# Where a fused attention block splits its weights, and in which order it projects and evacuates the context

## Chip, cores and metric

One core of one Trainium2 chip. The metric is device time in microseconds (us) of one launch, the median of several runs. TensorE, VectorE, ScalarE, GpSimd and SyncE are called PE, DVE, ACT, POOL and SP, as in the profile; PEld is PE's weight load.

## What is computed

One block over 8 batches of 64 tokens of width 512: an attention block (self-attention, cross-attention to a context of 1601 tokens, a feed-forward layer, a layer norm behind each), then a delta-rule attention with a moving average, then a mixture of 8 experts. The change lies in the first third, the attention block, cut here to what matters:

```
x  = input_tensor
sa = mha(x, x, x, Wq1, Wk1, Wv1, bv1, causal=True)
x  = layernorm(sa + input_tensor, g1, be1)
k  = einsum('btd,hde->bhte', encoder_output, Wk2)     # 8 x 1601 context rows
v  = einsum('btd,hde->bhte', encoder_output, Wv2) + bv2
ca = softmax(q k^T * scale) v                         # 16 heads of 32
x  = layernorm(x + ca, g2, be2)
ffn = relu(x @ Wf1 + bf1) @ Wf2 + bf2
```

## The kernel before

Every engine has one instruction list, written out by hand, and the engines meet at semaphores. An engine works its list strictly in order.

**Splits.** An accurate fp32 product is made of three fp32r products: an operand is split into a high part (ACT rounds it) and a low part (DVE or POOL subtracts the high part), and high x high, high x low and low x high are summed in PSUM. `high_weights(act, m)` and `low_weights(eng, m)` split the cross-attention weights, m = 0 for keys and m = 1 for values: one instruction each over 128 x 3584 elements (L693, L698). `act_cast` and `pool_low` split one of seven pieces of the context, 128 x 768 elements (L659, L677).

**Self stage (0 to 105 us).** `dve_self` masks and shifts the scores of four token tiles (`shifted(t)`), divides the outputs (`normalised(t)`), adds the residual and applies a layer norm. The norm of a tile needs POOL: DVE writes mean and variance, POOL's `norm_rstd` makes 1/sqrt (L180, L181), and DVE's last step (L193) waits for it. PE transposes the four normed tiles (L472) and then makes the queries of the cross-attention (L480), which need all four. In `pool_self` the seven `pool_low` of the first context half stand between the four `norm_rstd(pool, link, 1, t)`.

**Cross stage (105 to 880 us).** The context of a batch is worked in two halves, 16 halves s in all. Keys and values of a half come from seven block products P1 to P7 in place of eight, so a half has 14 key jobs (a product, a half u of its columns) and 14 value jobs (a product; unit "a" is two token tiles, "b" one). Odd halves have 65 tokens more, whose values come from two `rest` jobs, R0 (6 matmuls) and R1 (18 matmuls). A job goes to one of two PSUM banks, `ring[0]` or `ring[1]`, waits until the bank's last job was copied out (`pe_bank_copied`), and is then copied by ACT or, where it is added to an earlier product, by DVE (`job_evacuated`; P1, P5 and P3 are DVE's).

The attention itself runs in 64 rounds n, eight to a batch, four heads each: scores, maximum (DVE), exponential (ACT), transposes of the probabilities (`pe_turn_probs`), outputs. `spread` deals the jobs of a half over the three or four slots between the steps of four rounds, by an estimate of each job's time. In the first round after a batch (n = 8, 16, ..., 56) DVE also joins the two halves of the batch before: `dve_join_factors` is a chain of seven small instructions (L1070 to L1074), `dve_join_scale` one more (L1081).

Of the kernel before, what the change touches and what calls it, by code (L numbers as in the profile page):

```python
# [16 lines left out]
ALU = mybir.AluOpType  # L17
# [25 lines left out]
def build(nc, a, out):  # L43
# [168 lines left out]
    def pool_self(pool, link):  # L212
        link(pool.memset(ident[:, :], 0.0))
        pool.affine_select(out=ident[:, :], in_=ident[:, :], compare_op=ALU.not_equal, fill=1.0, base=0,
                           pattern=[[-1, P]], channel_multiplier=1).then_inc(sem("ident_ready"), 1)
        link(pool.memset(mhalf[:, :], -0.5))
        for t in range(NT):
            norm_rstd(pool, link, 0, t)
        link(pool.memset(mask[:, :, :], 0.0))
        for i, half in enumerate((slice(0, S), slice(S, P))):  # L220
            pool.affine_select(out=mask[half, :, :], in_=mask[half, :, :], compare_op=ALU.is_ge, fill=MASKED, base=0,
                               pattern=[[0, NC], [-1, S]], channel_multiplier=1).then_inc(sem("mask_ready"), 1)
            pool.wait_ge(sem("mask_ready"), i + 1)
        for i, v_ in enumerate((v_self, v_swap)):
            pool.memset(v_[:, :, :, E:E + 1], 1.0).then_inc(sem("ones_ready"), 1)
            pool.wait_ge(sem("ones_ready"), i + 1)
        link(pool.memset(ones[:, :], 1.0))
        pool_weight_sums(pool, link, 0)
        pool_weight_sums(pool, link, 1)
        pool_sums(pool, link, 0)  # L230
        for t in range(NT):
            for i in ((P2, P1), (P6, P7, P4), (P5, P3), ())[t]:
                pool_low(pool, 0, i)
            norm_rstd(pool, link, 1, t)

    def values_copies(eng, copy, t):

# [6 lines left out]
    def dve_self(dve, link):  # L244
# [23 lines left out]
        for c in (0, 1):  # L268
            dve.wait_ge(sem("self_proj_done"), NC + c + 1)
            dve.tensor_copy(kT_self[:, c, :], bank[c]).then_inc(sem("self_qk_copied"), 1)  # L270
        low_weights(dve, 0)

        nmax16 = nmax[:, :, :].rearrange("p a b -> p (a b)")

# [16 lines left out]
        values_copies(dve, dve.tensor_copy, 0)  # L291
        shifted(1)
        values_copies(dve, dve.tensor_copy, 2)

        def normalised(t):
            dve.wait_ge(sem("outputs_done"), 2 * (t + 1))
# [17 lines left out]
        for c in (0, 1):  # L314
            dve.wait_ge(sem("turned"), 2)
            dve.tensor_copy(nT[:, c, :], bank[c]).then_inc(sem("turned_copied"), 1)
        low_weights(dve, 1)

    def act_self(act):
        def weights_high(i):  # L320
# [9 lines left out]
        for c in (2, 3):  # L330
            act.wait_ge(sem("self_proj_done"), c + 1)
            act.mul(qT1[:, c, :], bank[4 + c], SCALE).then_inc(sem("self_qk_copied"), 1)
        high_weights(act, 0)
        for c in (2, 3):
            act.wait_ge(sem("self_proj_done"), NC + c + 1)
            act.copy(kT_self[:, c, :], bank[c]).then_inc(sem("self_qk_copied"), 1)
# [6 lines left out]

        exponentials(0)
        values_copies(act, act.copy, 1)
        exponentials(1)
        values_copies(act, act.copy, 3)
        for i in (P2, P1):
# [143 lines left out]
    def side(n):  # L492
        return n % 8 // 4
# [27 lines left out]

    def paired(s, kind):

        units = (0, 1) if kind == "k" else ("b", "a")
        return [(s, kind, u, m) for m in SEGMENTS for u in units]

    def spread(jobs, slots):
# [14 lines left out]
    def all_slots(rounds):  # L542
        return [(n, q) for n in rounds for q in range(slots_of(n))]

    rests = [[(s, "v", "rest", m) for m in (0, 1)] if s % 2 else [] for s in range(NS)]
    spread(paired(0, "v") + paired(1, "k") + paired(1, "v") + rests[1], all_slots(range(-1, 3)))
    for s_ in range(2, NS):
        last_ = s_ == NS - 1
        spread(paired(s_, "k") + paired(s_, "v") + rests[s_], all_slots(range(4 * s_ - 5, 4 * s_ - 1)) + ([(NR - 5, q) for q in range(4)] + [(NR - 4, 0)] if last_ else []))
    NJ = len(JOBS)  # L550

    def job_bank(k):
        s, kind, u, m = JOBS[k]
        return m if u == "rest" else int(u in (1, "a"))

    def job_owner(k):
        s, kind, u, m = JOBS[k]
# [17 lines left out]

    def operands_of(job):
        s, kind, u, m = job
        return ((P5,), (P5, P3))[m] if u == "rest" else (m,)

    def last_use(s, i):  # L580
        return max(k for k in range(NJ) if JOBS[k][0] == s and i in operands_of(JOBS[k]))
# [92 lines left out]
    def pool_low(pool, s, i):  # L674
        w = width_of(s, i)
        pool.wait_ge(sem("ctx_high"), 7 * s + i + 1)
        pool.tensor_tensor(x_l[s % 2][i][:, :, 0:w], x_f[s % 2][i][:, :, 0:w], x_h[i][:, :, 0:w].bitcast(F32), ALU.subtract)\  # L677
            .then_inc(sem("ctx_low"), 1)
# [59 lines left out]
    def pe_project(pe, k):  # L738

        s, kind, u, m = JOBS[k]  # L740
        out = ring[job_bank(k)]
        pe_bank_copied(pe, k)
        pe.wait_ge(sem("ctx_low"), 7 * s + max(operands_of(JOBS[k])) + 1)
        if kind == "v":
            pe.wait_ge(sem("split_low"), 2)

        def x_part(i):
            return {"h": x_h[i], "l": x_l[s % 2][i]}

        def w_part(mat, i):  # L750
            return {"h": wb_h[mat][:, i], "l": wb_l[mat][:, i]}

        if kind == "k":
            w, x, wt = width_of(s, m), x_part(m), w_part(0, m)
            last = three_products(pe, out[:, 0:w], m, s, lambda q, c: wt[q][:, c, u * P:(u + 1) * P],
                                  lambda q, c: x[q][:, c, 0:w], m in OPENS)
        elif u == "rest":
            rows = W1 - W0
            parts = ((P5, P1, 0, True),) if m == 0 else ((P3, P2, 0, True), (P5, P5, G, False), (P3, P3, G, False))
            for i, of, col, opens in parts:  # L760
                x, wt = x_part(i), w_part(1, of)
                last = three_products(pe, out[0:rows, col:col + G], i, s, lambda q, c: x[q][:, c, W0:W1],
                                      lambda q, c: wt[q][:, c, :], opens)
        else:
            x, wt = x_part(m), w_part(1, m)
            for t in ((0, 1) if u == "a" else (2,)):
                col = (t % 2) * G
                last = three_products(pe, out[:, col:col + G], m, s, lambda q, c: x[q][:, c, t * P:(t + 1) * P],
                                      lambda q, c: wt[q][:, c, :], m in OPENS and t != 1)
        last.then_inc(sem("job_done"), 1)  # L770
# [17 lines left out]
    def job_evacuated(eng, copy, k):  # L788
# [2 lines left out]
        owner = job_owner(k)  # L791
        eng.wait_ge(sem("job_done"), k + 1)
        if u == "rest":
            rows = slice(0, W1 - W0)
            both, src = v[1][rows, value_tile(1, 0, 3), :], ring[job_bank(k)][rows, :]
            if m == 0:
                copy(both.rearrange("p (h e) -> p h e", h=2), src[:, 0:G].unsqueeze(1).to_broadcast([W1 - W0, 2, G]))\
                    .then_inc(sem("job_copied_a"), 1)
                return
            eng.wait_ge(sem("job_copied_a"), COUNTS["a"][written_before(k)])  # L800
            eng.tensor_tensor(both, src, both, ALU.add).then_inc(sem("job_copied_v"), 1)
            return
        dst, src = job_views(k)
        if m in ADDED:
# [289 lines left out]
    def dve_cross(dve, link):  # L1094
# [3 lines left out]
        for n in range(-1, NR):  # L1098
# [29 lines left out]
                dve_mix(dve, n)  # L1128
            if more:
                dve_turned(dve, n + 1, 1)  # L1130
            dve_jobs(dve, PLAN[n + 1][2])
            if joins and n % 2 == 0:
                dve_join_factors(dve, link, b - 1)
            if n in X_B:
                dve_x_b_stats(dve, link, X_B.index(n))
            if more and side(n + 1):
                dve_turned(dve, n + 1, 2)
            if n in X_B:
# [1274 lines left out]
```

## Time and profile before

| | |
|---|---|
| time, median of 3 runs | 1453.29 us (1452.12 to 1453.47) |
| time of the profiled execution | 1453.29 us |
| its span, first to last instruction | 1452.0 us |
| PE busy | 1393.7 us, 96% of the span |
| DVE / ACT / POOL busy | 57% / 45% / 31% |
| share of PE in the chain that ended last | 86% |
| mean granted PE clock | 0.982 |

The span is the profiler's view of the same execution whose time stands above it; 1.3 us lie outside it. Matmuls are pipelined and their ends are modelled, so PE's 96% says that PE had work, not that it ran at its peak. A share over the span is a mean over stages: the self stage is far less full than the cross stage.

### The profile page before, as it was taken

The numbers are of one execution on the slowest core, as the hardware profiler recorded it, in microseconds if no ns is written. First come the engines' busy times: TensorE is split into PE (matmuls) and PEld (weight loads), VectorE is DVE, ScalarE is ACT, GpSimd is POOL, SyncE is SP. The second block draws the span as 40 slices with busy tenths as digits, with TensorE's granted clock in tenths as the row PEclk, the third lists the DMA queues.
The fourth block names the chain that finished last, engine by engine and source line by source line (L and its number), as shares of the span: only waits on it lengthen the run. The fifth ranks groups of instructions, "written<-read, shape, count | busy, mean of one in ns | idle before, by whom it ended". The sixth has DMA issues, their size and how long they took to land.

```text
span 1452.0 us, 32187 instructions
## 1 busy us (share of the span) xinstructions
PE 1393.7 (96%) x13464; PEld 1062.0 (73%) x13464; DVE 822.8 (57%) x1396; ACT 660.3 (45%) x1423; POOL 449.1 (31%) x330
## 2 busy tenths in 40 slices
PE   9699999999999999999999988999899999999998
PEld 7568888888888888888888767874596744444444
DVE  5863356565655565565565666367675544444444
ACT  3434455565565646555556553434233133333332
POOL 5664344444452445434535006020242000000000
PEclk9889999999999999999999999999899899999999
DMA  7101011100111011101110046014010188888881
GB/s 275 49 15 45 2 48 45 49 27 20 49 45 46 5 46 49 46 1 49 46 49 2 2 172 234 0 71 191 0 33 1 59 343 345 346 344 346 343 346 49
DMA packets 36559, 153.59 MB, mean 106 GB/s; under 512 B 5056, under 2 KB 5056, under 8 KB 24128
## 3 DMA queue, kind: packets, MB, share of 16 engines
q1 hardware_dynamic: 36416, 151.53, 27.3%
q8 instruction: 109, 1.79, 0.5%
q14 instruction: 34, 0.28, 0.1%
HBM read 150.47 MB, written 1.05 MB: 104 GB/s over the span
## 4 chain that ended last, share of the span: by engine, by line
PE 86%; DVE 8%; ACT 2%; issue 2%; POOL 1%; DMA 1%; SPq 0%; DVEq 0%; ACTq 0%
PE ring L734 34%; PE ring L2150 8%; PE turnbank L841 7%; PE pv L2205 6%; PE pv L2150 4%; PE sc L823 4%; PE sc L1750 3%; PE pv L859 3%; PE sc L1318 3%; PE ring L1330 2%; PE sc L2221 1%; DVE nm L1015 1%; PE sc L480 1%; PE sc L1789 1%; ACT prob L920 1%
## 5 line engine op out<-in xcount | busy, mean ns | idle before, releaser
L677 POOL TENSOR_TENSOR x_l<-x_f,x_h 128x768 fp32r<-128x768 f32 (+1 forms) x112 | 214.2, 1930 | 390.8 <-ACT x_h L659 390.5
L734 PE MATMUL ring<-wb_h,x_h 128*128 128x256 f32 (+1 forms) x736 | 218.5, 297 | 2.1 <-ACT v L808 1.9
L734 PE MATMUL ring<-wb_h,x_l 128*128 128x256 f32 (+1 forms) x736 | 206.3, 280 | 0.0
L734 PE MATMUL ring<-wb_l,x_h 128*128 128x256 f32 (+1 forms) x736 | 206.3, 280 | 0.0
L1015 DVE TENSOR_REDUCE nm<-sc 128x2 f32<-128x898 f32 (+1 forms) x128 | 129.4, 1021 | 84.1 <-PE sc L823 83.9
L734 PE MATMUL ring<-x_h,wb_h 128*128 128x384 f32 (+1 forms) x448 | 165.0, 368 | 1.0 <-ACT kT L808 1.0
L920 ACT ACTIVATE prob<-sc,nm 128x384 f32<-128x384 f32 (+1 forms) x256 | 155.9, 617 | 17.5 <-DVE nm L1020 11.2
L734 PEld LDWEIGHTS ring<-wb_h,x_h 128*128 128x128 f32 (+1 forms) x736 | 135.4, 184 | 28.6 <-issue 13.8
L734 PE MATMUL ring<-x_h,wb_l 128*128 128x384 f32 (+1 forms) x448 | 155.2, 346 | 0.0
L734 PE MATMUL ring<-x_l,wb_h 128*128 128x384 f32 (+1 forms) x448 | 155.0, 346 | 0.0
L841 PE MATMUL turnbank<-ident,prob 128*128 128x128 f32 x864 | 133.4, 277 | 8.4 <-ACT prob L920 5.1
L734 PEld LDWEIGHTS ring<-wb_l,x_h 128*128 128x128 f32 (+1 forms) x736 | 135.6, 184 | 0.2
L734 PEld LDWEIGHTS ring<-wb_h,x_l 128*128 128x128 f32 (+1 forms) x736 | 135.1, 184 | 0.0
L1007 DVE COPY pT<-turnbank 128x512 f32<-128x512 f32 x124 | 85.3, 688 | 83.8 <-PE turnbank L841 81.7
L2150 PE MATMUL ring<-w_raw,disp 128*64 128x512 f32 (+1 forms) x640 | 115.1, 596 | 0.0
L841 PEld LDWEIGHTS turnbank<-ident,prob 128*128 128x128 f32 x864 | 97.7, 140 | 20.3 <-ACT prob L920 10.9
L808 ACT COPY v<-ring 128x256 f32<-128x256 f32 (+1 forms) x128 | 61.3, 486 | 110.3 <-PE ring L734 109.5
L808 ACT COPY kT<-ring 128x384 f32<-128x384 f32 (+1 forms) x128 | 63.1, 493 | 102.7 <-PE ring L734 101.7
L734 PEld LDWEIGHTS ring<-x_h,wb_h 128*128 128x128 f32 x448 | 84.7, 189 | 22.4 <-issue 15.1
L659 ACT CAST x_h<-x_f 128x768 fp32r<-128x768 f32 (+1 forms) x112 | 96.1, 878 | 2.3 <-PE ring L734 2.3
L806 DVE TENSOR_TENSOR v<-ring,v 128x256 f32<-128x256 f32 x96 | 53.5, 557 | 72.5 <-PE ring L734 72.0
L806 DVE TENSOR_TENSOR kT<-ring,kT 128x384 f32<-128x384 f32 (+1 forms) x96 | 55.5, 579 | 57.5 <-PE ring L734 57.5
(515 smaller groups left out, 2672.3 us busy)
## 6 DMA issues: line engine op xcount, KB each, us to landing
w_raw<-in_ew SPq DMA_DIRECT2D x96, 1024.0 KB, 10.2
x_f<-in_ctx SPq DMA_DIRECT2D x48, 384.0 KB, 5.1
x_f<-in_ctx SPq DMA_DIRECT2D x16, 452.0 KB, 3.7
wf1b<-in_wf SPq DMA_DIRECT2D x1, 2560.0 KB, 17.3
wf2b<-in_wf SPq DMA_DIRECT2D x1, 2560.0 KB, 23.5
wf1a<-in_wf SPq DMA_DIRECT2D x1, 1536.0 KB, 7.9
wf2a<-in_wf SPq DMA_DIRECT2D x1, 1536.0 KB, 11.5
xin<-in_x SPq DMA_DIRECT2D x1, 1024.0 KB, 5.6
```

The source lines that it names most:

```text
L659: act.copy(x_h[i][:, :, 0:w], x_f[s % 2][i][:, :, 0:w]).then_inc(sem("ctx_high"), 1)
L677: pool.tensor_tensor(x_l[s % 2][i][:, :, 0:w], x_f[s % 2][i][:, :, 0:w], x_h[i][:, :, 0:w].bitcast(F32), ALU.subtract)\
L734: m = pe.matmul(out, stationary(u, c), moving(w, c), start=opens and c == 0 and n == 0, stop=c == 1 and n == 2, skip_group_check=True)
L806: eng.tensor_tensor(dst, src, dst, ALU.add).then_inc(sem("job_copied_v"), 1)
L808: copy(dst, src).then_inc(sem(f"job_copied_{owner}"), 1)
L823: m = pe.matmul(sc[S * j:S * j + S, i, FIRST[r]:FIRST[r] + w], qT[rows, c, b * S:(b + 1) * S], kT[r][rows, c, k0:k0 + w], start=True, stop ...
L841: m = pe.transpose(turned_bank(i)[0:w, s * P:(s + 1) * P], prob[:, head, t0:t0 + w], ident[:, :])
L920: act.activation(prob[:, i, 0:WIDTHS[r]], sc[:, i, score_columns(r)], ACT.Exp, bias=nm[:, b % 2, r, h:h + 1], accum_out=psum[:, b % 2, r, ...
L1007: dve.tensor_copy(dst, src).then_inc(sem("turned_v"), 1)
L1015: ins = dve.tensor_reduce(new, sc[:, 2 * i:2 * i + 2, score_columns(r)], AX.X, ALU.max, negate=True)
L2150: k = pe.matmul(out, disp[:, c, columns], w_raw[n % NSLOT][:, c, :], start=c == 0, stop=c == NC - 1)
L2205: k = pe.matmul(down_bank[0:CAP, :], ht[:, 4 * q + f, :], wt[:, f, :], start=q == 0 and f == 0 and i == 0, stop=q == 3 and f == 3 and i == 2)
```

## The change

Four things are edited.

1. In the self stage the split of the key weights moves later on ACT (behind the first exponential) and on DVE (behind the value copies of tile 2). The low part of the value weights moves from DVE to the end of POOL's list for this stage. POOL's `pool_low` calls are put in another order among the `norm_rstd` calls.
2. The two units of a value product are made in the order "a", "b", and "a" takes `ring[0]`.
3. The two `rest` jobs come between the key jobs and the value jobs of an odd half, not behind the value jobs. Both go to `ring[1]`; R1 adds to what R0 left in the bank, so that the same products are summed in another way, again 6 and 18 matmuls. R0 is copied to one half of the columns and no longer to both.
4. In DVE's list the copies of a round's third slot move behind the join factors (and behind the statistics of a later norm).

```diff
@@ pool_self @@
-        for t in range(NT):
-            for i in ((P2, P1), (P6, P7, P4), (P5, P3), ())[t]:
-                pool_low(pool, 0, i)
-            norm_rstd(pool, link, 1, t)
+        for i in (P2, P1, P6, P7, P4):
+            pool_low(pool, 0, i)
+        norm_rstd(pool, link, 1, 0)
+        pool_low(pool, 0, P5)
+        norm_rstd(pool, link, 1, 1)
+        pool_low(pool, 0, P3)
+        norm_rstd(pool, link, 1, 2)
+        norm_rstd(pool, link, 1, 3)
+        pool.wait_ge(sem("split_low"), 1)
+        low_weights(pool, 1)
@@ dve_self @@
             dve.tensor_copy(kT_self[:, c, :], bank[c]).then_inc(sem("self_qk_copied"), 1)
-        low_weights(dve, 0)
...
         shifted(1)
         values_copies(dve, dve.tensor_copy, 2)
+        low_weights(dve, 0)
...
             dve.tensor_copy(nT[:, c, :], bank[c]).then_inc(sem("turned_copied"), 1)
-        low_weights(dve, 1)
@@ act_self @@
             act.mul(qT1[:, c, :], bank[4 + c], SCALE).then_inc(sem("self_qk_copied"), 1)
-        high_weights(act, 0)
...
         values_copies(act, act.copy, 1)
+        high_weights(act, 0)
         exponentials(1)
@@ order of the jobs @@
-        units = (0, 1) if kind == "k" else ("b", "a")
+        units = (0, 1) if kind == "k" else ("a", "b")
...
-    spread(paired(0, "v") + paired(1, "k") + paired(1, "v") + rests[1], all_slots(range(-1, 3)))
+    spread(paired(0, "v") + paired(1, "k") + rests[1] + paired(1, "v"), all_slots(range(-1, 3)))
...
-        spread(paired(s_, "k") + paired(s_, "v") + rests[s_], ...
+        spread(paired(s_, "k") + rests[s_] + paired(s_, "v"), ...
...
     def job_bank(k):
-        s, kind, u, m = JOBS[k]
-        return m if u == "rest" else int(u in (1, "a"))
+        return int(JOBS[k][2] in (1, "b", "rest"))
...
-        return ((P5,), (P5, P3))[m] if u == "rest" else (m,)
+        return ((P1,), (P2, P5, P3))[m] if u == "rest" else (m,)
@@ pe_project @@
-            parts = ((P5, P1, 0, True),) if m == 0 else ((P3, P2, 0, True), (P5, P5, G, False), (P3, P3, G, False))
-            for i, of, col, opens in parts:
-                x, wt = x_part(i), w_part(1, of)
+            parts = ((P1, 0, True),) if m == 0 else ((P2, 0, False), (P5, G, True), (P3, G, False))
+            for i, col, opens in parts:
+                x, wt = x_part(i), w_part(1, i)
@@ job_evacuated @@
-            both, src = v[1][rows, value_tile(1, 0, 3), :], ring[job_bank(k)][rows, :]
+            upper, lower, bank_ = v[1][rows, t, G:2 * G], v[1][rows, t, 0:G], ring[job_bank(k)]
             if m == 0:
-                copy(both.rearrange("p (h e) -> p h e", h=2), src[:, 0:G].unsqueeze(1).to_broadcast([W1 - W0, 2, G]))\
-                    .then_inc(sem("job_copied_a"), 1)
+                copy(upper, bank_[rows, 0:G]).then_inc(sem("job_copied_a"), 1)
                 return
             eng.wait_ge(sem("job_copied_a"), COUNTS["a"][written_before(k)])
-            eng.tensor_tensor(both, src, both, ALU.add).then_inc(sem("job_copied_v"), 1)
+            copy(lower, bank_[rows, 0:G])
+            eng.tensor_tensor(upper, bank_[rows, G:2 * G], upper, ALU.add).then_inc(sem("job_copied_v"), 1)
@@ dve_cross @@
                 dve_turned(dve, n + 1, 1)
-            dve_jobs(dve, PLAN[n + 1][2])
             if joins and n % 2 == 0:
                 dve_join_factors(dve, link, b - 1)
             if n in X_B:
                 dve_x_b_stats(dve, link, X_B.index(n))
+            dve_jobs(dve, PLAN[n + 1][2])
```

## Rows read from the trace of the kernel before

**Rows 1.** Windows by stage: busy us (instructions) per engine, then clock, DMA share, GB/s

```profile
40.00:70.00 30.00, 21.12 (x387) 17.23 (x385) 23.88 (x26) 12.40 (x18) 18.79 (x11) 0.82 0.17 59
70.00:100.00 30.00, 23.98 (x209) 18.21 (x210) 24.42 (x33) 11.82 (x16) 18.63 (x11) 0.79 0.00 1
200.00:800.00 600.00, 595.53 (x7000) 526.15 (x6999) 350.99 (x664) 342.40 (x856) 266.77 (x156) 1.00 0.10 35
```

**Rows 2.** Chain that ended last, first 170 us: start, us, what

```profile
88.42 0.66 PE sc L472 x4
...
91.23 13.73 PE sc L480 x32
```

**Rows 3.** Timeline of DVE, self stage: start, us, instruction, [idle before <-releaser]

```profile
34.02 4.62 DVE L698 TENSOR_TENSOR wb_l<-wb_f,wb_h 128x3584 fp32r<-128x3584 f32 x1 [2.02 <-ACT wb_h L693]
38.57 1.21 DVE L283 TENSOR_TENSOR s<-sc,mask 128x1024 f32<-128x1024 f32 x1
...
54.69 1.23 DVE L283 TENSOR_TENSOR s<-sc,mask 128x1024 f32<-128x1024 f32 x1 [3.21 <-PE sc L415]
...
62.68 0.75 DVE L189 SCALAR_TENSOR_TENSOR sa<-sa,mv,g 128x512 f32<-128x512 f32 x1
64.26 2.22 DVE L193 SCALAR_TENSOR_TENSOR xa<-sa,rstd,be 128x512 f32<-128x512 f32 x1 [0.83 <-POOL rstd L181]
...
68.90 2.08 DVE L287 TENSOR_TENSOR s<-s,nmax 128x1024 f32<-128x1024 f32 x1
...
87.61 0.75 DVE L193 SCALAR_TENSOR_TENSOR xa<-sa,rstd,be 128x512 f32<-128x512 f32 x1 [0.82 <-POOL rstd L181]
...
90.40 7.12 DVE L698 TENSOR_TENSOR wb_l<-wb_f,wb_h 128x3584 fp32r<-128x3584 f32 x1
```

**Rows 4.** Timeline of POOL, self stage

```profile
64.12 5.78 POOL L677 TENSOR_TENSOR x_l<-x_f,x_h 128x768 fp32r<-128x768 f32 x3
...
89.22 4.55 POOL L704 TENSOR_TENSOR xa<-xa,bv 128x2048 f32<-128x2048 f32 x1 [1.72 <-PE sc L472]
93.85 5.34 POOL L665 TENSOR_TENSOR x_f<-x_f,x_f 128x768 f32<-128x768 f32 x1
```

**Rows 5.** Timeline of ACT, self stage

```profile
59.42 2.28 ACT L659 CAST x_h<-x_f 128x768 fp32r<-128x768 f32 x3
...
78.65 3.19 ACT L693 CAST wb_h<-wb_f 128x3584 fp32r<-128x3584 f32 x1
```

**Rows 6.** Windows of about 1 us, columns as in rows 1

```profile
58.00:59.00 1.00, 0.00 (x0) 0.00 (x0) 0.42 (x1) 0.54 (x1) 0.00 (x0) 0.98 0.00 0
59.00:60.00 1.00, 0.73 (x4) 0.67 (x5) 0.24 (x2) 1.00 (x2) 0.00 (x0) 0.50 0.00 0
...
78.00:79.00 1.00, 0.06 (x4) 0.09 (x5) 0.93 (x4) 1.00 (x3) 1.00 (x1) 0.50 0.00 0
...
82.60:83.00 0.40, 0.40 (x3) 0.40 (x2) 0.40 (x1) 0.00 (x0) 0.00 (x0) 0.67 0.00 0
```

**Rows 7.** Timeline of DVE, round 8

```profile
249.73 0.68 DVE L1007 COPY pT<-turnbank 128x512 f32<-128x512 f32 x1
250.77 0.63 DVE L806 TENSOR_TENSOR kT<-ring,kT 128x449 f32<-128x449 f32 x1 [0.37 <-PE ring L734]
251.32 0.17 DVE L1070 TENSOR_TENSOR jf<-den,jf 128x16 f32<-128x16 f32 x1
...
252.42 0.17 DVE L1074 TENSOR_TENSOR jf<-jf 128x16 f32<-128x16 f32 x1
```

**Rows 8.** Timeline of PE, round 8: the first matmul behind the last key job

```profile
250.57 0.27 PE L734 MATMUL ring<-wb_h,x_h 128*128 128x256 f32 x1
```

**Rows 9.** Waits of PEld, 114 to 830 us: waited for, us in total, times, longest

```profile
PEld turnbank L841 <- ACT prob L920: 10.0, 18, 1.5
...
PEld ring L734 <- ACT v L808: 6.1, 22, 1.7
```

**Rows 10.** Timeline of PE, round 60

```profile
854.61 0.99 PE L859 MATMUL pv<-pT,v 128*32 128x64 f32 x56 [0.83 <-issue]
```

More of the change, by code:

```diff
@@ L545, in build @@
     rests = [[(s, "v", "rest", m) for m in (0, 1)] if s % 2 else [] for s in range(NS)]
-    spread(paired(0, "v") + paired(1, "k") + paired(1, "v") + rests[1], all_slots(range(-1, 3)))
+    spread(paired(0, "v") + paired(1, "k") + rests[1] + paired(1, "v"), all_slots(range(-1, 3)))
     for s_ in range(2, NS):
         last_ = s_ == NS - 1
-        spread(paired(s_, "k") + paired(s_, "v") + rests[s_], all_slots(range(4 * s_ - 5, 4 * s_ - 1)) + ([(NR - 5, q) for q in range(4)] + [(NR - 4, 0)] if last_ else []))
+        spread(paired(s_, "k") + rests[s_] + paired(s_, "v"), all_slots(range(4 * s_ - 5, 4 * s_ - 1)) + ([(NR - 5, q) for q in range(4)] + [(NR - 4, 0)] if last_ else []))
     NJ = len(JOBS)
     def job_bank(k):
-        s, kind, u, m = JOBS[k]
-        return m if u == "rest" else int(u in (1, "a"))
+        return int(JOBS[k][2] in (1, "b", "rest"))
     def job_owner(k):
@@ L793, in job_evacuated @@
         if u == "rest":
-            rows = slice(0, W1 - W0)
-            both, src = v[1][rows, value_tile(1, 0, 3), :], ring[job_bank(k)][rows, :]
+            rows, t = slice(0, W1 - W0), value_tile(1, 0, 3)
+            upper, lower, bank_ = v[1][rows, t, G:2 * G], v[1][rows, t, 0:G], ring[job_bank(k)]
             if m == 0:
-                copy(both.rearrange("p (h e) -> p h e", h=2), src[:, 0:G].unsqueeze(1).to_broadcast([W1 - W0, 2, G]))\
-                    .then_inc(sem("job_copied_a"), 1)
+                copy(upper, bank_[rows, 0:G]).then_inc(sem("job_copied_a"), 1)
                 return
             eng.wait_ge(sem("job_copied_a"), COUNTS["a"][written_before(k)])
-            eng.tensor_tensor(both, src, both, ALU.add).then_inc(sem("job_copied_v"), 1)
+            copy(lower, bank_[rows, 0:G])
+            eng.tensor_tensor(upper, bank_[rows, G:2 * G], upper, ALU.add).then_inc(sem("job_copied_v"), 1)
             return
```

## Prediction

> **What bounds the kernel now.** I read the windows by stage first. From 200 to 800 us PE is busy for 595.5 of 600 us at full clock, while from 40 to 100 us it has work for 21 to 24 us of each 30, at a mean clock near 0.8 [rows 1]. So the cross stage pays for every wait put on PE and has little to give back, and the self stage is set by something else. The chain of waits says by what: it reaches PE's last transposes at 88.42 us out of DVE, and runs on through the 13.73 us of query matmuls, which need all four normed tiles [rows 2]. So I read DVE's timeline line by line, with POOL's and ACT's beside it [rows 3 to 5]. What is to be seen is not only the order but durations that change: the same norm step L193 takes 2.22 us at 64.26 and 0.75 us at 87.61, and the same split L698 takes 4.62 and 7.12 us [rows 3].
>
> The reason stands in POOL's list. At 64.12, 0.14 us ahead of the slow L193, POOL started a piece of 1.93 us (5.78 for three) [rows 4]; DVE's step ended 0.43 us behind the end of that piece. At 89.22 POOL began an addition of 4.55 us, to 93.77; the split issued on DVE at 90.40 ended 3.75 us after that, at 97.52; and POOL's next instruction, issued at 93.85, took 5.34 us and so ended a little under 1.7 us behind the split's end [rows 3, 4]. One of the two works, the other stands until the whole instruction is over. By these rows a DVE instruction with two operands in SBUF pays the remaining time of whatever POOL has running.
>
> **Self stage, the splits that are moved.** ACT's split of the key weights only went ahead of copies that wait for PE. DVE's part, now at 34.02 to 38.64, ends as the first mask step starts at 38.57: taking it away frees nothing, as that step needs the scores too. At its new place DVE stood idle 3.21 us, up to 54.69 [rows 3]. Alone it takes 3.75 us, so it ends about 0.3 us late; with a `pool_low` that it may hold back, about 1 us later. That is covered by PE's first outputs, which DVE waits for next; uncovered it costs 1 us.
>
> **The order on POOL.** Now `norm_rstd` of tile 0 comes as soon as the variance is there: L189 starts at 62.68 and L193 at 64.26 [rows 3]. After the change POOL must first do P6, P7 and P4, whose casts start on ACT at 59.42 [rows 5], then about 60.6. With 0.76 us for the first cast, three pieces of 1.93 us and one L189 of 0.75 us let through, POOL is free at about 67.9, the root at 68.8, and L193 ends at 69.6 (0.75 us, nothing behind it on POOL) where it ended at 66.48: +3.1 us. Behind it L287 gets back the 0.86 us that it now loses (2.08 against about 1.22 alone) [rows 3], and tile 1 loses some 0.65 us to P5's piece. I take +2.9 us at tile 3; bounds 0 (casts early enough) and 4 (one more piece and a half).
>
> **The value weights' low part on POOL.** On DVE it ran beside the query matmuls, at 90.40, where DVE had nothing else to do: nothing is saved. On POOL it is queued right behind the fourth `norm_rstd`, and its inputs are old by then (ACT's part starts at 78.65 and takes 3.19 us [rows 5]). So POOL starts it just as the root goes out, 0.14 us before DVE's last L193, as at 64.12. Its length isn't in the trace: by the 4.55 us for 2048 columns [rows 4] 3584 columns take 8.0 us, by a small piece (1.93 for 768) 9.0; I take 8.0, the nearer size. L193 then takes 8.0 - 0.14 + 0.43 = 8.3 us in place of 0.75: +7.5 us, and PE's last transposes, the queries and the whole cross stage wait for it. Bounds: +1.5 (a slowdown as at 64.12, not a hold) and +8.5.
>
> The Trainium skill, "SBUF — State Buffer", section "Who interferes with whom", has DVE and GpSimd share a port pair that is locked for a whole instruction, by issue order, when the DVE instruction has two SBUF inputs and GpSimd reads SBUF. By that rule the term is the 7.5 us above, and the split at 90.40 agrees with it; by a shared bandwidth it would be the 1.5 us.
>
> POOL's own work behind the split (the bias addition, the sums of the next half) starts after the transposes as now, without the 3.5 us that L665 now stands: no cost.
>
> **The clock.** PE's clock fell from 0.98 to 0.50 at 59 us after 2 us with next to no matmuls, and PE, all but idle at 78 us, had it back only at about 82.6 [rows 6]. The longer wait for tile 3 leaves PE idle for about 8 us, so I expect it to fall again: 3.6 us at half speed cost 1.8 us. Bounds 0 and 4.
>
> **Cross stage, R0.** The deal of the jobs, worked out for the new list, puts R0 directly behind the half's last key job (P3, u = 1) in the third slot of rounds 8, 16, 24, 32, 40 and 48 (halves 3 to 13), where the first "b" stands now. That key job also used `ring[1]`, so PE must wait until DVE has added it in; now the next job has the other bank and starts at once, at 250.57 [rows 8]. And these are the rounds in which DVE's copies move behind the join factors. DVE ends its L1007 at 250.41; the factors take 1.27 us (251.32 to 252.59), then L806 0.63 us [rows 7]: ready at 252.35, R0 at about 252.45. PE stands 1.9 us, six times: +11.4 us. Queued behind R0 on PE are the last transposes of the round and the scores of the next, so DVE's maxima and ACT's exponentials shift with it. Bounds: 0.85 us each if the factors were not in the way (L806 ends at 251.40), 5.1 in all, and 2.5 us each if the factors also met a POOL instruction, 15.
>
> Half 1 and half 15 have R0 elsewhere, without factors: up to 0.85 us each for the bank, and in half 15 R1 stands directly behind R0 and waits for its copy, about 0.5; together +1.5 us. R1's two copies instead of one are each below L806's 0.63 us and lie beside the next "a", which uses the other bank; uncovered in eight halves they would cost 0.6 each, 5 us. In round 60 the outputs already wait 0.83 us for R1 [rows 10]; now the last "b" of P3 stands there, added behind DVE's second maximum: +0.7.
>
> **Units in the order a, b.** An "a" ties up its bank while only a "b" covers its copy. Runs a, b, a within a slot go from 17 to 12 in the new deal; PE's waits for such ACT copies are 6.1 us in 22 [rows 9]; 5/17 of them make -2 us. Bounds -6.1 and 0. The statistics moved in three other rounds pass no DVE copy: nothing.
>
> **Sum.** 2.9 + 7.5 + 1.8 + 11.4 + 1.5 + 0.7 - 2 = +23.8 us. The profiled execution took 1453.29 us (span 1452.0 and 1.3 outside), which is also the median: 1477.1 us.
>
> **Rivals.**
> 1. POOL's split slows L193 by its present factor only, or DVE gets in first: 6 us less, and the gap is too short for the clock, 1.8 less: 1469 us. For it: only 0.14 us decide the order. Against: 90.40 to 97.52. Chance 0.14.
> 2. R0 finds its bank free (DVE ahead, or another slot's work between): 12.9 us less, 1464 us. Against: the copies sit behind the factors in DVE's list. Chance 0.12.
> 3. Both at once, so that the change does next to nothing: 1477.1 - 7.5 - 1.8 - 12.9 = 1455 us. Chance 0.05.
> 4. Faster: the join factors, now between DVE's copies and the next maximum, are done while DVE waits for PE, so seven rounds start their maximum 1.27 us earlier; PE's waits for probabilities, 10.0 us in all [rows 9], have room for these 8.9 us. With the self stage neutral: 1444 us. It decides where R0 waits under 1.27 us, and only if L193 isn't held. Chance 0.08.
>
> **The numbers.** The forecast has 0.58, and 0.03 is left for what I don't see. The likeliest case alone spans 1470 to 1485. With rivals 1 and 2 the range is 1462 to 1485. Below 0.2% (2.9 us) this kernel's runs can't tell a change from none: rival 3 is mostly that. Faster 0.08, same 0.05, slower 0.87.
>
> **What would show it.** In the new profile: an L698 on POOL of about 8 us, and L193 of tile 3 of about 8.3 us beside it; transposes of tile 3 near 99 us; clock 0.5 behind them; PE idle ahead of R0 in rounds 8 to 48, put down to DVE's L806, with the factors before it. I am wrong if L193 stays under 2.3 us, if POOL starts later than DVE there, or if PE's idle time in the cross stage doesn't grow by some 10 us.

## The result, and the profile after

The changed kernel takes 1491.22 us (median of five runs, 1490.49 to 1494.41) where the kernel before, on the same chip, takes 1453.47 (1452.12 to 1454.57): a ratio of 1.0264, interval 1.025 to 1.0277. That is slower by 37.8 us. The forecast was slower by 23.8, 1477.1 with a range to 1485. The side was right; the size was not, and the time lies outside the range.

The profiled execution has a span of 1489.5 us against 1452.0. To see where the 37.5 us arise I took the start of the scores matmuls of each round, counted from 0, in both traces and watched the distance grow.

| piece of the program | growth, us | forecast, us |
|---|---|---|
| to DVE's L193 of tile 3 (87.61 to 89.13) | +1.5 | +2.9 |
| length of that L193 (0.75 to 8.14) | +7.4 | +7.5 |
| from there to the scores of round 0 | +2.6 | +1.8 |
| scores of round 0 to 8 (113.27 to 227.70; after, 124.79 to 242.64) | +3.4 | part of +2.2 |
| six rounds with R0 in their third slot, +1.8 each | +10.8 | +11.4 |
| the rounds behind them, +0.54 each | +3.2 | 0 |
| the second rounds behind them, +0.94 each, by and large | +5.5 | 0 |
| scores of round 56 to 63 (the last at 863.63; after, at 900.12) | +2.1 | rest of the +2.2 |
| units in the order a, b | in the rows above | -2 |
| behind the cross stage | +1.0 | 0 |

The rows add up to 37.5 us and the forecasts to 23.8.

**The self stage.** DVE's timeline, after (start, us, instruction, idle before), against [rows 3]:

```profile
50.74 3.89 DVE L702 TENSOR_TENSOR wb_l<-wb_f,wb_h 128x3584 fp32r<-128x3584 f32 x1
...
62.01 1.40 DVE L189 SCALAR_TENSOR_TENSOR sa<-sa,mv,g 128x512 f32<-128x512 f32 x1
...
67.79 0.75 DVE L193 SCALAR_TENSOR_TENSOR xa<-sa,rstd,be 128x512 f32<-128x512 f32 x1 [4.39 <-POOL rstd L181]
...
89.13 8.14 DVE L193 SCALAR_TENSOR_TENSOR xa<-sa,rstd,be 128x512 f32<-128x512 f32 x1 [0.82 <-POOL rstd L181]
```

POOL's timeline, after, against [rows 4]:

```profile
61.04 5.81 POOL L681 TENSOR_TENSOR x_l<-x_f,x_h 128x768 fp32r<-128x768 f32 x3 [2.98 <-ACT x_h L663]
...
88.99 7.74 POOL L702 TENSOR_TENSOR wb_l<-wb_f,wb_h 128x3584 fp32r<-128x3584 f32 x1
```

Both waits sit where they were expected. Tile 0's L193 starts at 67.79 because POOL works three pieces first. Tile 3's starts 0.14 us behind POOL's split and ends at 97.27, just over half a microsecond behind the split's end (96.73). The chain of waits, after, which [rows 2] answers to, now has this step on it, and PE's windows (columns as in [rows 1]) show the clock behind the gap:

```profile
89.13 8.15 DVE xa L193
...
97.33 1.12 PE sc L477 x4
```

```profile
88.50:97.30 8.80, 1.44 (x13) 1.20 (x11) 8.17 (x2) 0.00 (x0) 8.22 (x2) 0.75 0.00 0
97.40:103.00 5.60, 5.60 (x18) 5.08 (x19) 2.09 (x4) 2.04 (x4) 4.41 (x1) 0.50 0.00 1
103.00:104.00 1.00, 1.00 (x4) 0.52 (x3) 0.00 (x0) 0.00 (x0) 0.92 (x2) 0.96 0.00 0
```

PE worked 1.44 us of the 8.8 and had a granted clock of 0.50, the 1.2 GHz level, for the 5.6 us that followed, as at 59 us [rows 6]. 5.6 us at half speed cost 2.8 us; 2.6 was measured to round 0.

**The cross stage.** The window of 200 to 800 us, after, against its row in [rows 1]: PE is busy for 576.02 in place of 595.53 us.

```profile
200.00:800.00 600.00, 576.02 (x6717) 507.03 (x6716) 339.93 (x641) 329.18 (x831) 261.33 (x154) 1.00 0.11 36
```

The clock is 1.00 as before, so these are waits. The waits of PEld between 114 and 860 us, after (waited for, us in all, times, longest), against [rows 9]; this window ends 30 us later, as the same rounds do:

```profile
PEld ring L738 <- DVE kT L810: 18.2, 15, 2.0
PEld ring L738 <- ACT v L812: 17.0, 31, 2.0
PEld turnbank L845 <- ACT prob L924: 16.7, 25, 1.2
```

Only the first, 5.6 us in 9 waits before, was in the forecast as growing. The second was 6.1 us and was to shrink; the third was 10.0. One batch's joining shows all three, as PEld's timeline, after:

```profile
267.25 0.13 PEld L738 LDWEIGHTS ring<-wb_h,x_h 128*65 128x65 f32 x1 [1.96 <-DVE kT L810]
...
274.94 0.42 PEld L845 LDWEIGHTS turnbank<-ident,prob 128*128 128x128 f32 x4 [1.17 <-ACT prob L924]
...
291.04 0.19 PEld L738 LDWEIGHTS ring<-wb_h,x_h 128*128 128x128 f32 x1 [0.96 <-ACT v L812]
```

*First wait, R0.* DVE's timeline, after, against [rows 7], has the L810 of the last key job behind the factors; PE's R0 starts at 267.25 where [rows 8] had PE going on at once.

```profile
264.67 0.68 DVE L1011 COPY pT<-turnbank 128x512 f32<-128x512 f32 x1
265.26 0.17 DVE L1074 TENSOR_TENSOR jf<-den,jf 128x16 f32<-128x16 f32 x1
...
266.37 0.17 DVE L1078 TENSOR_TENSOR jf<-jf 128x16 f32<-128x16 f32 x1
266.58 0.62 DVE L810 TENSOR_TENSOR kT<-ring,kT 128x449 f32<-128x449 f32 x1
```

*Second and third wait, ACT.* Its timeline, after, in the two rounds that follow:

```profile
273.17 0.59 ACT L812 COPY v<-ring 128x512 f32<-128x512 f32 x1 [3.92 <-PE ring L738]
273.65 0.59 ACT L924 ACTIVATE prob<-sc,nm 128x384 f32<-128x384 f32 x1
...
287.29 1.57 ACT L663 CAST x_h<-x_f 128x768 fp32r<-128x768 f32 x2
288.76 0.58 ACT L924 ACTIVATE prob<-sc,nm 128x384 f32<-128x384 f32 x1
...
289.88 0.84 ACT L663 CAST x_h<-x_f 128x768 fp32r<-128x768 f32 x1
290.60 0.39 ACT L812 COPY v<-ring 128x256 f32<-128x256 f32 x1
```

R1, 18 matmuls, now heads the first slot of the round. The slot's value job comes behind it, so the job's copy at 273.17 comes late, ACT had stood for 3.92 us, and the four exponentials are queued behind that copy on ACT's list; PE's transposes of the probabilities then wait 1.17 us. In the round after, most value jobs stand one slot or two later than before. ACT's list has three casts of context pieces ahead of the slot's copy of a "b" (290.60), and the next matmuls in that bank wait 0.96 us.

### The profile page after: what moved, and what is told of

Read it like the earlier page. It is cut to its first block, busy times and chain, and to the rows that moved or that the text cites. A ratio compares the mean times of both kernels' runs of the same rounds, so it can differ in the third digit from the quotient of the medians.

```text
span 1489.5 us, 32189 instructions
## 1 busy us (share of the span) xinstructions
PE 1396.8 (94%) x13464; PEld 1063.9 (71%) x13464; DVE 822.7 (55%) x1403; ACT 658.2 (44%) x1423; POOL 447.7 (30%) x331
## 3 DMA queue, kind: packets, MB, share of 16 engines
q1 hardware_dynamic: 36416, 151.53, 26.6%
## 4 chain that ended last, share of the span: by engine, by line
PE 81%; DVE 10%; ACT 4%; issue 3%; POOL 1%; DMA 1%; SPq 0%; ACTq 0%; DVEq 0%; POOLq 0%
PE ring L738 32%; PE ring L2154 8%; PE turnbank L845 6%; PE pv L2209 6%; PE pv L2154 4%; PE sc L827 4%; PE sc L1754 3%; PE sc L1322 3%; PE pv L863 2%; ACT prob L924 2%; PE ring L1334 2%; ACT x_h L663 1%; PE sc L2225 1%; DVE nm L1019 1%; DVE xa L193 1%
## 5 line engine op out<-in xcount | busy, mean ns | idle before, releaser
L845 PEld LDWEIGHTS turnbank<-ident,prob 128*128 128x128 f32 x864 | 97.9, 140 | 26.5 <-ACT prob L924 18.7
L812 ACT COPY v<-ring 128x512 f32<-128x512 f32 (+1 forms) x128 | 61.6, 484 | 114.9 <-PE ring L738 113.6
L810 DVE TENSOR_TENSOR v<-ring,v 128x512 f32<-128x512 f32 x96 | 53.5, 557 | 67.5 <-PE ring L738 66.9
L914 ACT COPY pT<-turnbank 128x512 f32<-128x512 f32 x92 | 54.2, 589 | 77.4 <-PE turnbank L845 76.6
```

Source lines behind the costliest of these rows:

```text
L812: copy(dst, src).then_inc(sem(f"job_copied_{owner}"), 1)
L845: m = pe.transpose(turned_bank(i)[0:w, s * P:(s + 1) * P], prob[:, head, t0:t0 + w], ident[:, :])
L914: act.copy(dst, src).then_inc(sem("turned_a"), 1)
```

## The experiments

Each edit is of the changed kernel unless it is said to be of the kernel before. "First scores" is how much later than before the scores of round 0 start (11.5 us in the changed kernel), "cross growth" what is added up to round 63 (25.0 us); both are read from one profiled execution each, in which a spell of lower clock can weigh 1 to 3 us. The kernel before took 1453.3 to 1453.5 us (medians) beside each set of these runs, so that their times can be set against one another.

**e1, the value split back on DVE.**

```diff
-        pool.wait_ge(sem("split_low"), 1)
-        low_weights(pool, 1)
@@ dve_self, behind the copies of nT @@
+        low_weights(dve, 1)
```

> The changed kernel with one edit undone: the low part of the value weights is split on DVE again, behind its nT copies, and not on POOL. Theory (POOL's split holds DVE's last norm step): L193 of tile 3 back from 8.14 to 0.75 us, PE's gap ahead of the last transposes back to about 1 us, PE's clock stays up, so 7.4 + 2.6 us less than the changed kernel: about 1481 us. Rival (that norm step only looks long, the gap has another cause, such as a late input of the transposes): 1489 to 1491 us.

Measured: 1482.08 us, ratio 1.0194 (1.0177 to 1.0211), 9.1 us less than the change. First scores +2.1, cross growth 26.6. DVE's timeline in e1:

```profile
89.36 0.75 DVE L193 SCALAR_TENSOR_TENSOR xa<-sa,rstd,be 128x512 f32<-128x512 f32 x1 [0.82 <-POOL rstd L181]
```

The hold and the clock behind it are this split's. What remains at the first scores is the order on POOL: where that is undone too (e11), they come 0.4 us earlier than before, with the key weights' split still at its new place, which thus costs nothing.

**e2, the split still on POOL, held until DVE has written tile 3.**

```diff
         pool.wait_ge(sem("split_low"), 1)
+        pool.wait_ge(sem("normed"), 2 * NT)
         low_weights(pool, 1)
```

> The changed kernel with one wait more: POOL keeps the split of the value weights, but starts it only once all four tiles are normed. Theory (it is the overlap with L193 that costs, not the engine that splits): the same as with the split on DVE, about 1481 us; the split, 7.7 us, then lies beside the query matmuls, and DVE's two-operand steps of that time have PSUM inputs. Rival (POOL is too slow for this split anywhere: the value jobs, or the sums of the next half behind it on POOL, come late): PE waits for split_low or for the casts of half 1, 1485 to 1491 us.

Measured: 1483.51 us, ratio 1.0205 (1.0188 to 1.0222); first scores +2.4. POOL's and DVE's timelines in e2:

```profile
90.91 7.81 POOL L703 TENSOR_TENSOR wb_l<-wb_f,wb_h 128x3584 fp32r<-128x3584 f32 x1 [0.99 <-issue]
```

```profile
90.02 0.75 DVE L193 SCALAR_TENSOR_TENSOR xa<-sa,rstd,be 128x512 f32<-128x512 f32 x1 [0.82 <-POOL rstd L181]
```

The split takes as long as in the change and costs about as little as on DVE. So the engine was not the fault, but which of two instructions, both released by the same root, starts first: POOL's does so by 0.14 to 0.15 us in every trace where the split follows the root on POOL's list (the change, e3 to e7 and e10), and L193 takes 8.13 to 8.16 us in all of them. A wait of about 2 us on POOL turns the order round and gives back 7.7 us. The cross growth is 28.1, the 3.1 us more all in rounds 0 and 1, where PE's clock fell to 0.72 (126 to 132 us) and 0.73 (144 to 150).

**e3, the copies of the third slot ahead of the factors again** (part 4 undone).

```diff
+            dve_jobs(dve, PLAN[n + 1][2])
             if joins and n % 2 == 0:
                 dve_join_factors(dve, link, b - 1)
             if n in X_B:
                 dve_x_b_stats(dve, link, X_B.index(n))
-            dve_jobs(dve, PLAN[n + 1][2])
```

> The changed kernel with one edit undone: in DVE's list the copies of the third slot stand ahead of the join factors again. Theory (R0 waits for DVE's addition of the last key job, which waits for the factors): the wait of PE's weight load at R0 falls from 1.96 to about 0.85 us in six rounds, 1.1 us each: 1484.5 us. Rival (DVE's next maximum then starts later by the factors and gives it back): 1489 to 1491 us, with the wait at R0 at 0.85 and longer waits for probabilities.

Measured: 1483.66 us, ratio 1.0212 (1.0195 to 1.0229), 7.6 us less. The step at R0 falls from 1.80 to 0.93 us in each of the six rounds. The waits of PEld in e3 (114 to 860 us):

```profile
PEld ring L738 <- DVE kT L810: 13.5, 16, 1.1
```

Of R0's wait, 0.87 us is the factors and 0.93 the shared bank. The first is worth 5.2 us in the six rounds; the trace grows 4.2 us less in the cross stage, as 0.9 us are lost again between the scores of rounds 58 and 59 (see e9). The medians say 7.6; in the traces 3.0 us more lie behind round 63, in the feed-forward layer, whose clock varies (see e8).

**e4, the banks taken alternately along the list of jobs**, so that R0 is not in the bank of the key job ahead of it (R1 stays in R0's bank).

```diff
     def job_bank(k):
-        return int(JOBS[k][2] in (1, "b", "rest"))
+        return (k - sum(1 for i in range(k + 1) if JOBS[i][2:] == ("rest", 1))) % 2
```

> The changed kernel with another rule for the banks: they alternate along the whole list of jobs, R1 shares R0's, so R0 never takes the bank of the last key job. Theory (the bank is what R0 waits for): the waits at R0 vanish, 1.6 to 1.8 us in six rounds and about 1 us each in halves 1 and 15: 1479 us; what stays are the later waits of the same halves (for probabilities about 1.0, for ACT's copy 0.7 per odd half). Rival (R0's wait is hidden time and comes back at the next scores): 1489 to 1491 us.

Measured: 1478.01 us, ratio 1.0171 (1.0154 to 1.0188), 13.2 us less; cross growth 12.4 in place of 25.0. R0's step is -0.02 us, though the copies still stand behind the factors. The waits of PEld in e4:

```profile
PEld ring L738 <- DVE kT L810: 5.4, 8, 0.7
PEld turnbank L845 <- ACT prob L924: 17.9, 26, 1.2
```

So R0's whole wait needs the shared bank; the factors only lengthen it. The other two steps, 0.54 and 0.95 us, stay, and so do the waits for probabilities: they have another cause.

**e5, ACT's exponentials ahead of the copies in the rounds that R1 opens.**

```diff
-            act_jobs(act, mine[:1])
+            late = any(JOBS[k][2] == "rest" for k in PLAN[n + 1][0])
+            if not late: act_jobs(act, mine[:1])
             if more: act_exp(act, n + 1, 0)
-            act_jobs(act, mine[1:2])
+            if not late: act_jobs(act, mine[1:2])
             if more: act_exp(act, n + 1, 1)
+            if late: act_jobs(act, mine[:2])
```

> The changed kernel with ACT's list changed in the eight rounds whose first slot (in half 1: third, where nothing changes) holds R1: ACT does the first two exponentials before it copies the first value job, and not behind it. Theory (PE's new wait for probabilities, 1.17 us a round behind R1, comes from ACT standing in front of the copy of the first value job, which R1 has pushed 1.9 us back on PE, while the maxima are long there): that wait vanishes in six rounds, about 1 us each: 1485 us. Rival (the exponentials are late because the maxima are, DVE having to copy R1 between them): the wait stays, 1490 to 1492 us.

Measured: 1485.32 us, ratio 1.0209 (1.019 to 1.0228), 5.9 us less. The step of that round goes from +0.54 to -0.52. ACT's timeline and PEld's waits in e5:

```profile
273.21 0.58 ACT L924 ACTIVATE prob<-sc,nm 128x384 f32<-128x384 f32 x1 [1.38 <-DVE nm L1024]
...
275.75 0.59 ACT L812 COPY v<-ring 128x512 f32<-128x512 f32 x1 [1.30 <-PE ring L738]
```

```profile
PEld turnbank L845 <- ACT prob L924: 9.8, 19, 1.1
```

The waits for probabilities are back at what [rows 9] had. This shows the second step: R1 at the head of a slot delays exponentials that have nothing to do with it.

**e6, the units in the order b, a** (part 2 undone; the banks go with them).

```diff
-        units = (0, 1) if kind == "k" else ("a", "b")
+        units = (0, 1) if kind == "k" else ("b", "a")
...
-        return int(JOBS[k][2] in (1, "b", "rest"))
+        return int(JOBS[k][2] in (1, "a", "rest"))
```

> The changed kernel with the value units in the order b, a again (b in ring 0, a in ring 1), the rests still ahead of them. Theory (the order of the units is a small matter either way; what costs is where the rests stand): R0 waits as before, R1 is followed by b, so ACT's first copy comes 0.7 us sooner: 1487 to 1493 us. Rival (the order a, b makes the later waits of the odd halves, 0.54 + 0.94 us per odd half): those go, 1481 us.

Measured: 1486.45 us (1486.06 to 1490.73), ratio 1.022 (1.0202 to 1.0237), 4.8 us less than the change. If the new order had given 2 us, as the forecast had it, undoing it would have cost 2. In the trace, the longest of its four executions (1490.73), the cross growth is 24.0, only 1.0 less. From the scores of round 0 to those of round 1 it adds 0.0 us where the change adds 2.2: that piece is the order's. The waits of PEld in e6 change places:

```profile
PEld ring L738 <- ACT v L812: 13.6, 25, 1.7
PEld ring L738 <- DVE v L810: 9.8, 17, 0.7
```

3.4 us fewer behind ACT, 9.2 more behind DVE, and the wait of 2.01 us in the first round is down to 0.59. By trace and medians the order costs between 1 and 5 us in all; what takes part of the first round's 2.2 us back later stays open.

**e7, POOL's order back**, `pool_low` between the roots as before, the split still at the end.

```diff
-        for i in (P2, P1, P6, P7, P4):
-            pool_low(pool, 0, i)
-        norm_rstd(pool, link, 1, 0)
...
+        for t in range(NT):
+            for i in ((P2, P1), (P6, P7, P4), (P5, P3), ())[t]:
+                pool_low(pool, 0, i)
+            norm_rstd(pool, link, 1, t)
```

> The changed kernel with the pieces of the context among the four norm steps of POOL in the old order; the split of the value weights stays at their end, on POOL. Theory (the new order delays the root of tile 0 by about 4 us and gives part of it back, 1.5 us in all at tile 3): L193 of tile 0 back at about 64 us and at 2.2 us long, the last transposes 1.5 us earlier, 1489.5 us. Rival (the order is neutral, as DVE gets an undisturbed L193 of tile 0 for it): 1491 us with the last L193 starting at 89.1 as in the changed kernel.

Measured: 1490.37 us, ratio 1.0251 (1.023 to 1.0271), not to be told from the change. Yet the first scores come 3.2 us earlier (+8.4). DVE's timeline in e7, and a window in the first round:

```profile
87.36 8.14 DVE L193 SCALAR_TENSOR_TENSOR xa<-sa,rstd,be 128x512 f32<-128x512 f32 x1 [0.82 <-POOL rstd L181]
```

```profile
132.00:138.00 6.00, 6.00 (x39) 5.88 (x37) 0.69 (x1) 2.27 (x4) 4.36 (x3) 0.72 0.01 3
```

Tile 3 starts its last step 1.8 us earlier, which bears out the order's share (1.5 by the milestones); the other 1.4 us of the start are the clock, at 0.74 from 95.5 to 101 us where the change has 0.50. What the start gained was lost in rounds 0 and 1, at a granted clock of 0.72 from 132 to 138 us where the change has 1.00. PE stood for 2.01 us at 131.58 just before. Behind such waits of about 2 us PE's clock fell in some executions and not in others.

**e8, of the kernel before: POOL waits behind each root until DVE has written the tile.** If the overlap with POOL is what lengthens L193, the kernel before can gain by it too.

```diff
             norm_rstd(pool, link, 1, t)
+            pool.wait_ge(sem("normed"), NT + t + 1)
```

> The kernel before, with one wait more on POOL: behind each root of the four tiles POOL waits until DVE has written that tile's norm, and only then splits the next pieces. Theory (a POOL instruction started ahead of DVE's norm step holds it for its whole length): L193 of tiles 0 and 1 falls from 2.22 to 0.75 us, and the chain through DVE ends up to 2.9 us earlier: 1450.5 us. Rival (the pieces that POOL splits later then meet DVE's next two-operand steps instead): 1452 to 1453.5 us.

Measured: 1453.11 us, ratio 0.9991 (0.998 to 1.0003): no change that can be told. DVE's timeline in e8 (tile 0, 2.22 us long in [rows 3]):

```profile
63.39 0.75 DVE L193 SCALAR_TENSOR_TENSOR xa<-sa,rstd,be 128x512 f32<-128x512 f32 x1 [0.83 <-POOL rstd L181]
```

First scores and round 63 come 2.4 us earlier, but the feed-forward layer takes them back:

```profile
877.60:897.60 20.00, 17.62 (x67) 13.91 (x67) 14.60 (x19) 8.93 (x16) 14.61 (x20) 0.83 0.75 255
```

The clock there is 0.83 where the kernel before has 1.00. PE is not full in this stretch (17.62 of 20 us), and whether the clock falls varies: this layer took from 73.7 to 76.6 us in the executions I compared. The gain in the stage is shown, the gain in the total is not.

**e9, of the kernel before: the factors ahead of the copies, alone** (part 4 alone, the test of rival 4).

```diff
-            dve_jobs(dve, PLAN[n + 1][2])
             if joins and n % 2 == 0:
                 dve_join_factors(dve, link, b - 1)
             if n in X_B:
                 dve_x_b_stats(dve, link, X_B.index(n))
+            dve_jobs(dve, PLAN[n + 1][2])
```

> The kernel before, with only the new place of the join factors in DVE's list (ahead of the copies of the third slot). Theory (the factors cost only where the next job has the bank of the copy behind them, and here it has the other bank): nothing, within 0.5 us of the kernel before in the trace, 1453 us. Rival (the faster one of the forecast: seven maxima start 1.27 us earlier): 1444 us.

Measured: 1453.17 us, ratio 0.9991 (0.9982 to 1.0). Round 63 comes 1.2 us earlier, 1.0 of it between the scores of rounds 58 and 59. PEld's timeline there, of the kernel before and of e9:

```profile
823.01 0.42 PEld L841 LDWEIGHTS turnbank<-ident,prob 128*128 128x128 f32 x4 [1.49 <-ACT prob L920]
```

```profile
821.75 0.42 PEld L841 LDWEIGHTS turnbank<-ident,prob 128*128 128x128 f32 x4 [0.38 <-ACT prob L920]
```

So rival 4's mechanism is real, but in one of its seven rounds only, where it gives 1.0 us of the 8.9; in the other six the scores don't move by more than 0.1 us.

**e10, ACT's casts behind the slot's copy** in the round of the third step.

```diff
-            act_casts(act, n, 0)
+            held = n % 8 == 2 and n > 2
+            if not held: act_casts(act, n, 0)
...
-            act_casts(act, n, 1)
+            if not held: act_casts(act, n, 1)
             act_jobs(act, mine[:1])
+            if held: act_casts(act, n, 0); act_casts(act, n, 1)
```

> The changed kernel with ACT's casts moved in six rounds (n = 10, 18, ..., 50): they stand behind the third and fourth exponential and the first copy of the second slot, and no longer ahead of them. Theory (the 0.94 us that round 11 to 12 is longer is PE waiting for ACT's copy of P4's b, which the rests have moved into this slot behind three casts): that wait, 0.96 us in six odd halves, vanishes, 0.7 us each: 1487 us. Rival (the round is longer because more job time was dealt into it): the step stays 0.94 us longer, 1490 to 1492 us.

Measured: 1487.45 us, ratio 1.0235 (1.0215 to 1.0255), 3.8 us less. The step goes from +0.94 to -0.04, but the next round loses 0.54 us, and every other time the one behind it 0.13 to 0.17. The waits of PEld in e10 (114 to 900 us):

```profile
PEld ring L738 <- ACT v L812: 11.3, 25, 2.0
PEld turnbank L845 <- ACT prob L924: 20.7, 34, 1.2
```

In the same window the change has 17.0 and 18.7: 5.7 us fewer waits for copies, 2.0 more for probabilities. The casts have to be done sometime, and that they now meet the next exponentials is likely, but not shown. The cause of the step is shown; some three fifths of it come back in the rounds behind, and the cross growth is only 0.6 less, with 1.6 us lost to a lower clock (0.86 from 150 to 156 us) in round 1 of this execution.

**e11, all of them: split on DVE, POOL's order back, alternate banks, copies ahead of the factors, exponentials first, casts behind.** What is left of the change is the key split's place, the units' order, and the rests between the keys and the values.

> The changed kernel with its new places of the rests, of the key weights' split and the order a, b, but all five found costs mended together: the value weights split on DVE, POOL's old order, banks alternating, copies ahead of the factors, ACT's exponentials ahead of the copy behind R1, casts behind P4's copy. Theory (these costs make up the loss, and add): self stage back to the kernel before within 1 us, the joined batches within 0.5 us of it each, the first and the last batch still 2 to 4 us longer: 1456 us (1453 to 1460). Rival (mending one only uncovers the next wait): 1465 us or more.

Measured: 1460.86 us (1457.94 to 1463.29), ratio 1.0048 (1.0031 to 1.0065). 30.4 of the 37.8 us are undone, and the three steps are -0.02, -0.51 and -0.05. The time is a little above the expected range's end, 7.4 us slower than before: the trace has about 4 us of it in rounds 0 to 3 (2.2 of them the order a, b in round 0, as e6 shows, and 1.6 in round 1, where PE's clock falls to 0.72 from 140 to 146 us) and 2.7 behind round 56, which was not taken apart further.

**e12, of the kernel before: POOL held as in e8, and in all rounds the first slot's casts behind ACT's exponentials.**

```diff
-            act_casts(act, n, 0)
             if more:
                 act_exp(act, n + 1, 2)
                 act_turned(act, n + 1, 0)
                 act_exp(act, n + 1, 3)
+            act_casts(act, n, 0)
```

> The kernel before, with POOL held apart from the four norm steps as in the run with that one edit, and ACT's casts of the first slot behind the third and fourth exponential in all rounds. Theory (both take work that can wait away from in front of work that PE waits for): 2.4 us less in the self stage, and PE's waits for probabilities (0.43 us in rounds behind a batch, 0.75 in half of the others) partly gone, 1 to 3 us less: 1448 to 1450 us. Rival (the casts then come late for POOL, and PE waits for the split pieces): 1453 us or more.

Measured: 1451.41 us (1449.14 to 1453.7, twelve runs), ratio 0.9986 (0.9977 to 0.9995). It is the only version that is faster than the kernel before beyond its interval, by 2.1 us. The profiled execution is the shortest of the twelve, with a clock of 0.990; its first scores are 2.4 us earlier and the cross stage 1.0 shorter. Waits for probabilities in e12 are 9.4 us in 15 against 10.9 in 20 in the same window of the kernel before (114 to 860 us). In the trace POOL's part is thus the larger; the medians don't show it, as POOL's part alone (e8) gained 0.4 us.

## Why the direction was right and the sum wrong

**The held L193: right.** 8.14 us where 8.3 was forecast, on a split of 7.74 where 8.0 was taken from the 2048-column addition. Rival 1 falls by the length of the step, and e2 shows that the order in time is the cause, not the engine. The Trainium skill, "SBUF — State Buffer", section "Who interferes with whom", has the one issued second blocked for the whole instruction; the trace agrees, 8.14 us beside 7.74.

**The order on POOL: too dear**, 1.5 for 2.9 (1.8 by e7). Tile 0's L193 ended at 68.54, 2.1 us later than before where 3.1 was worked out: POOL was through its three pieces at 66.85 and not at 67.9. By tile 3 DVE had made up 0.5 us of it: the chain of waits has DVE's own work there, from 84.85 to 87.53 us, and not POOL's pieces. The key weights' split was a sum gone wrong without harm: 3.75 us into an idle time of 3.21 end 0.54 us late and not 0.3, but DVE came to it early, at 50.74, and was through at 54.63.

**The clock: right in kind**, 2.6 us for 1.8, because the half level lasted 5.6 us where I had carried over the 3.6 of 79 to 82.6 us.

**R0: right in cause and size**, 1.8 us a round for 1.9. e3 and e4 split it as the bounds had it: 0.93 for the bank (0.85), 0.87 more for the factors. Rival 2 falls. In e4 the bank alone removes the wait, so the factors do no harm there without it.

**What failed: the step that costed the moved rests by their own copies and their bank alone.** It said that R1's copies "lie beside the next 'a', which uses the other bank", and put the rest at nothing. The copies do lie there. But R1's 18 matmuls went ahead of the first value job of a round, and most value jobs behind it moved by one slot or two. ACT's list was not re-read in that new order: it has exponentials behind the first job's copy and three casts ahead of a later one. Missing were 0.54 us (e5) and 0.94 us (e10) in each of six rounds, 8.7 us in all. The prediction did write that exponentials shift with R0, but only with R0's wait, as part of the same 1.9 us.

**Units in the order a, b: wrong sign.** The forecast had -2 us; undone, the order gives back 1.0 us in the trace and 4.8 in the medians (e6). The count of runs a, b, a fell as worked out, yet the waits for ACT's copies rose from 6.1 to 17.0 us. Most of the rise isn't the order's, as 13.6 us are left when it is undone, and e10 takes 5.7 us of it away by moving casts alone: where the copy stands in ACT's list matters, not only how many jobs lie between. Counting patterns was no substitute for following one.

**Halves 1 and 15 and the tail: too small**, 5.5 us for 2.2. PE's waits in the first rounds include 2.0 us behind a value copy and 2.1 behind a key copy (1.4 before), both on ACT, which the forecast, looking at R0, had nothing for. Of the 3.4 us up to round 8, the 2.2 in round 0 are the order's (e6 has 0.0), and R0's bank in half 1 makes 1.0 (e4 removes it; 0.85 was forecast). The last "b" at the tail costs 0.9 us for 0.7.

**Behind the cross stage**, the 1.0 us are 2.8 more in the feed-forward layer, 76.6 us long for 73.8, less 1.9 behind it. The layer's clock varies from one execution to the next, in e8 of the kernel before as well, so I don't lay it to the change.

**Range and chances.** The range ended at 1485, by the bounds of the terms that I had seen. 14 us of misses, 8.7 of them in places with a price of nothing, could not be held by bounds that were drawn around the others. Rival 4, the one on the other side, falls by e9, but for 1.0 us in one round, which the forecast had left out of its sum.

## What to carry to other kernels

When a job is moved in an engine's list, follow what is queued behind it on every engine that handles its output, one round at a time, before a price of nothing is written down: here two such shifts cost 8.7 us beside the 10.8 of the wait that was foreseen. Where two instructions on DVE and POOL are released by the same event and both read SBUF, DVE's with two operands, let the long one wait for the short one explicitly, as a lead of 0.14 us cost 7.4 us. Two jobs in a row in one PSUM bank put the copy's whole way through its engine's list on PE's path; with the banks alternating R0's wait was gone although the list stayed as it was (e4).

## What the runs showed of the hardware that was not expected

POOL holds up not only large DVE additions. In the kernel before, the timelines of DVE and POOL in round 7 have a copy of 64 x 16 elements on DVE, with one operand, that takes 1.46 us beside a POOL addition and 0.17 us where none has begun ahead of it:

```profile
237.91 1.46 DVE L1057 COPY jf<-nm 64x16 f32<-64x16 f32 x1
239.41 0.17 DVE L1058 COPY jf<-nm 64x16 f32<-64x16 f32 x1
```

```profile
237.50 1.84 POOL L666 TENSOR_TENSOR x_f<-x_f,x_f 128x768 f32<-128x768 f32 x1
```

The copy ends at 239.37, 0.03 us behind the end of POOL's piece. Of the eight such copies in the kernel before, the six that begin beside a POOL addition take 1.46 to 1.48 us and the two others 0.17. The prediction's "two operands in SBUF" was thus too narrow a condition. The Trainium skill, "SBUF — State Buffer", section "Who interferes with whom", lists copies in a two-port mode beside it; the trace agrees, 1.46 us for 0.17, if this copy ran in such a mode, which no row shows.

The other surprise is how much one execution differs from the next in PE's clock. After waits of about 2 us in the first rounds it fell to a mean of 0.72 over 6 us in some executions (e7, 132 to 138 us) and stayed at 1.00 in others (the change, 135 to 141 us), some 1.5 us each time. A gain of 2 us in one stage, as e8's, could not be read from its medians.
